# Two point-cloud passes that share their one-hots: made again, or stored and read back

## The chip, the cores and the metric

The kernel runs on one core of a Trainium2 chip. The metric is the device time of one execution in microseconds. The engines are named as in the profile: PE (TensorE), PEld (its weight loads), DVE (VectorE), ACT (ScalarE), POOL (GpSimd) and SP (SyncE, which only issues transfers here).

## The reference, cut to what matters

The block takes `x` (8, 32, 512) and `ctx_4096` (8, 512, 512) and adds three things to `x` in turn: a graph attention over the 512 points of each batch, a binary-weight attention, and a gated feed-forward layer. Nearly all of the time is in the first:

```python
inds_sorted = _sorted_indices(coords.transpose(0, 2, 1))   # 4 orders per batch
inds_list = [_window_inds(s) for s in inds_sorted]         # windows of K = 10 in each order
g1 = _get_graph_features(f0, inds_list, perm1, W_lin1, b_lin1)
h1 = _lrelu(_instance_norm(jnp.einsum('oc,bnkc->bonk', W_conv1, g1), (2, 3)))
feats1 = h1.max(axis=-1)
g2 = _get_graph_features(feats1.transpose(0, 2, 1), inds_list, perm2, W_lin2, b_lin2)
...
# in _get_graph_features: neighbours minus centre, then attention over the 10 neighbours
scores = jnp.einsum('bihd,bjhd->bhij', qh, qh) / np.float32(np.sqrt(headdim))
attn = jax.nn.softmax(scores, axis=-1)
out = jnp.einsum('bhij,bjhd->bihd', attn, qh).reshape(B * N, k, total)
```

The four sorted orders depend on the coordinates alone, so both layers use the same ones.

## The kernel before, in words

The batch of 8 is cut into two halves of `BH = 4`. There are four passes, `PASSES = [(0, 0), (1, 0), (0, 1), (1, 1)]` as (half, layer): pass 0 and pass 1 are the first layer of the two halves, pass 2 and pass 3 the second layer. Each pass goes through the sorted positions in `STEPS = 43` steps of 12. In a step s

- POOL forms neighbours minus centre (`form_x`, L647, into `xq`) and, for the step two back, multiplies the exponentials by the reciprocal of their sum (`normalise`, L665, into `at`);
- PE adds a mask (L1120) and the scores (L1128), subtracts the maximum (L1136), transposes the attention of the step three back (L1148) and multiplies that of the step four back with the values (L1160);
- DVE takes the maximum (L1506, `mx`), the sum (L1510, `sm`), the reciprocal (L1517, `rs`), and for the step five back adds (L1530), collects statistics (L1538) and takes the maximum over neighbours (L1543);
- ACT takes the exponential (L859) and moves the transposed attention out of PSUM (L867).

SP loads for each step a window of the values from DRAM (`window_in`, L531, `val<-value_scratch`, 42 KB in passes 0 and 1, 84 KB in passes 2 and 3) into one of `SLOTS = 4` buffers. It waits for the product of the step four back, so it runs four steps ahead of the use.

The points are put into sorted order by PE, as a product with one-hot matrices. A group n is one tile of 128 points of one batch: `one_hots` (L1398, on DVE) compares `iota` with the ranks for each of the 4 orders, four instructions of 128x512 in fp16, and `sort` (L916, on PE) multiplies the features with the group, eight matmuls. The groups stand in `perm`, with 8 slots, group n in slot n % 8. There are 16 groups per pass: n = 0 to 15 for pass 0, 16 to 31 for pass 1, 32 to 47 for pass 2, 48 to 63 for pass 3. Groups 32 to 47 are the same matrices as 0 to 15, and 48 to 63 the same as 16 to 31, since only the half decides them.

The sorting for a pass is done in the pass before. In each pass the groups of the next are used on PE in steps 10 to 25 (`prepare` from step 7 on, `sort` from its j = 3 on). In passes 0 and 1 DVE makes them in steps 6 to 21, one group a step; those steps are the ones for which `sorting(p, t)` is true, and in them DVE's and PE's work of a step stands in another order (`late` in DVE's `step`, `close` on both engines): the sum and the reciprocal come last on DVE, with the one-hots between them, and PE's transposition comes after its products and its sort. In pass 0 SP stores each group of 16 to 31 to `perm_scratch` (`perm_out`, L505, 512 KB, in SP's iterations 9 to 24), and in pass 2 it reads them back (`perm_in`, L513, in iterations 0 to 7 and 12 to 19), where PE waits for `perm_in` instead of `onehot`. In DVE's `prepare` a 128x528 subtraction (L1410) comes in steps 15, 19, 23 and 27 of each pass but the last.

The order of instructions on each engine is written out by these loops; nothing reorders it.

Of the kernel before, what the change touches and what calls it, by code (L numbers as in the profile page):

```python
# [14 lines left out]
F16 = mybir.dt.float16  # L15
# [4 lines left out]
B, C, N = 8, 32, 512  # L20
BH = 4
HALVES = B // BH
M = 4
# [3 lines left out]
NT = N // 128  # L27
# [8 lines left out]
STEPS = -(-N // G)  # L36
NPAD = STEPS * G
# [63 lines left out]
def build(nc, d):  # L101
    ctx = ExitStack()
    with ctx:
# [13 lines left out]
        perm_dram = nc.dram_tensor("perm_scratch", (NT * BH, 128, M * N), F16, kind="Internal").ap()  # L117
# [74 lines left out]
        perm = take(2 * M * NT * N, F16).rearrange("p (s m r) -> p s m r", s=8, r=N)  # L192
# [105 lines left out]
        def sorting(p, t):  # L298

            return p < 2 and 6 <= t < 6 + NT * BH  # L300
# [25 lines left out]
        PREP = 33  # L326
        UNIT_AT = 21
# [93 lines left out]
        def _(sp):  # L421
# [79 lines left out]
            def perm_out(j):  # L501

                n = NT * BH + j
                sp.wait_ge(S["onehot"], n + 1)
                sp.dma_start(perm_dram[j], perm[:, n % 8, :, :].rearrange("p m r -> p (m r)"))\  # L505
                    .then_inc(S[f"perm_out{n % 8}"], 16)

            def perm_in(j):

                n = 3 * NT * BH + j  # L510
                sp.wait_ge(S["sorted_psum"], n - 7)
                sp.wait_ge(S[f"perm_out{n % 8}"], 32)
                sp.dma_start(perm[:, n % 8, :, :].rearrange("p m r -> p (m r)"), perm_dram[j])\  # L513
                    .then_inc(S[f"perm_in{n % 8}"], 16)
# [44 lines left out]
            for p in range(len(PASSES)):  # L559
                for t in range(STEPS):  # L560
                    window_in(p, t)
                    for j in range(NT * BH):
                        if p == 0 and t == 9 + j:
                            perm_out(j)
                        if p == 2 and t == (j if j < 8 else j + 4):
                            perm_in(j)
# [329 lines left out]
        def _(pe):  # L896
# [3 lines left out]
            def prepare(q, j):  # L900
# [4 lines left out]
                def sort(b, nt):  # L905

                    n = NT * (BH * q + b) + nt
                    if q < 3:
                        pe.wait_ge(S["onehot"], n + 1)
                    else:  # L910
                        pe.wait_ge(S[f"perm_in{n % 8}"], 16 * ((n - 3 * NT * BH) // 8 + 1))
# [290 lines left out]
        def _(dve):  # L1202
# [185 lines left out]
            def one_hots(q, j):  # L1388
# [5 lines left out]
                if NT * BH + 8 <= n < 2 * NT * BH + 8:  # L1394
                    dve.wait_ge(S[f"perm_out{n % 8}"], 16 * ((n - NT * BH) // 8))
# [185 lines left out]
            for p in range(len(PASSES)):  # L1581
# [5 lines left out]
                if p + 1 < 3:  # L1587
                    for j in range(NT * BH):
                        plan.setdefault(6 + j, []).append(lambda j=j: one_hots(p + 1, j))
# [34 lines left out]
```

## Time and profile before

| | |
|---|---|
| median of 3 runs | 645.09 us (639.55 to 645.85) |
| the profiled execution | 643.92 us, its span 642.1 us |
| granted clock of PE, mean | 0.912 |
| PE, DVE, ACT, POOL busy | 506.6, 514.7, 347.9, 381.9 us |
| DMA | 53.96 MB, mean 84 GB/s |
| `perm_scratch<-arena` (stores of groups) | 16 of 512 KB, 3.3 us to landing |
| `arena<-perm_scratch` (loads of groups) | 16 of 512 KB, 7.9 us to landing |

The span is that of the traced work; what lies around it makes the rest of the execution's time. Passes 0 to 3 begin (first maximum on DVE) at 135.2, 243.9, 360.0 and 470.9 us. Before that the sort keys are compared and ranked; after it come the last half's attention and feed-forward.

Busy times of the page are sums over the whole span. A stretch is to be read by the table of stretches (busy time of each engine, granted clock, traffic), and a step by the distance between two maxima (`mx`, L1506) on DVE, of which there is one a step.

### The profile page before, as it was taken

What the parts mean: (1) busy time and instruction counts of PE and PEld (TensorE: products, weight loads), DVE (VectorE), ACT (ScalarE), POOL (GpSimd) and SP (SyncE); (2) the same over time, 40 slices, a digit from 0 to 9 for tenths busy, and PEclk for the clock granted to TensorE, in tenths of its full rate; (3) what the DMA queues carried; (4) which work ended last, traced back from release to release, by engine and by line L of the source; (5) the groups of instructions that cost most, each with busy time, mean ns of one, the idle gap of its engine ahead of it and who ended that gap; (6) DMA issues with size and microseconds to landing.
All of it is one profiled execution on the core that took longest, in us unless ns stands there. A gap on an engine that the chain in (4) does not pass through costs nothing.

```text
span 642.1 us, 15852 instructions
## 1 busy us (share of the span) xinstructions
PE 506.6 (79%) x5255; PEld 317.7 (49%) x5260; DVE 514.7 (80%) x1721; ACT 347.9 (54%) x741; POOL 381.9 (59%) x453
## 2 busy tenths in 40 slices
PE   1867774658778978887897989999797888888967
PEld 1622331234344645444475555567564556555646
DVE  6886599949998668999765797897689789889851
ACT  7459894834665635444554465555444553644241
POOL 9330595155558768555776866786575977765000
PEclk9989996969999989899899889999886968978978
DMA  3101651133643540120045375716515411111000
GB/s 81 26 1 23 160 94 35 41 88 104 226 179 149 109 66 25 39 58 15 14 104 130 118 222 175 212 44 148 116 40 163 141 41 34 40 31 31 7 0 34
DMA packets 45353, 53.96 MB, mean 84 GB/s; under 512 B 8032, under 2 KB 34984, under 8 KB 45248
## 3 DMA queue, kind: packets, MB, share of 16 engines
q1 hardware_dynamic: 36108, 46.68, 27.0%
q10 hardware_dynamic: 8320, 6.19, 3.1%
q8 instruction: 42, 0.69, 0.5%
q0 software_dynamic: 848, 0.11, 0.2%
q14 instruction: 35, 0.29, 0.1%
HBM read 29.74 MB, written 15.56 MB: 71 GB/s over the span
## 4 chain that ended last, share of the span: by engine, by line
POOL 39%; issue 20%; DVE 14%; PE 10%; DMA 9%; SPq 4%; ACT 2%; POOLq 0%; ACTq 0%; DVEq 0%
POOL xq L647 20%; POOL at L665 16%; DMA value_scratch<-cen 5%; DVE arena L1377 4%; DVE arena L1398 2%; PE bank L1148 2%; SPq L405 2%; PE bank L1128 2%; DMA arena<-split_scratch 1%; PE bank L983 1%; PE bank L1160 1%; PE bank L1120 1%; PE bank L990 1%; POOL arena L682 1%; DMA chunk_scratch<-ys 1%
## 5 line engine op out<-in xcount | busy, mean ns | idle before, releaser
L665 POOL TENSOR_TENSOR at<-ex,rs 120x336 f32<-120x336 f32 x172 | 131.5, 765 | 142.6 <-DVE rs L1517 142.1
L647 POOL TENSOR_TENSOR xq<-arena 128x480 f16<-128x480 f32 x172 | 181.0, 1053 | 25.7 <-ACT arena L735 20.3
L859 ACT ACTIVATE ex<-bank 120x336 f32<-120x336 f32 x172 | 77.4, 450 | 179.2 <-PE bank L1136 88.4
L1506 DVE TENSOR_REDUCE mx<-bank 120x16 bf16<-120x336 f32 x172 | 84.9, 494 | 79.4 <-PE bank L1128 78.3
L1148 PE MATMUL bank<-ident,at 120*84 120x120 f32 x688 | 112.2, 290 | 36.5 <-POOL at L665 35.1
L1148 PEld LDWEIGHTS bank<-ident,at 120*84 120x84 f32 x688 | 74.6, 130 | 73.0 <-POOL at L665 66.3
L867 ACT COPY atT<-bank 84x480 f32<-84x480 f32 x172 | 95.1, 553 | 26.9 <-PE bank L1148 25.7
L1160 PE MATMUL bank<-atT,val 84*32 84x120 f32 (+1 forms) x1376 | 98.1, 297 | 6.6 <-ACT atT L867 3.4
L1128 PE MATMUL bank<-arena,xq 128*128 128x84 f16 x1376 | 92.3, 216 | 11.9 <-DMA arena<-arena 5.6
L1128 PEld LDWEIGHTS bank<-arena,xq 128*128 128x128 f16 x1376 | 79.3, 105 | 29.3 <-POOL xq L647 12.1
L1510 DVE TENSOR_REDUCE sm<-ex 120x16 f32<-120x336 f32 x172 | 84.7, 492 | 0.0
L1160 PEld LDWEIGHTS bank<-atT,val 84*32 84x32 f32 (+1 forms) x1376 | 53.3, 131 | 41.3 <-issue 35.4
L1120 PE MATMUL bank<-inner_mask,rows_ind 128*128 128x336 bf16 x168 | 57.8, 344 | 16.6 <-ACT ex L859 15.9
L836 ACT ACTIVATE bank<-bank 128x512 f32<-128x512 f32 x96 | 55.6, 579 | 9.6 <-PE bank L1079 9.6
L1079 PE MATMUL bank<-arena 128*128 (+1 forms) x187 | 47.3, 401 | 16.6 <-ACT bank L836 12.3
L1538 DVE BATCH_NORM_STATS2 bst<-ys 128x6 f32<-128x120 f32 (+1 forms) x258 | 59.0, 257 | 1.2
L1398 DVE TENSOR_SCALAR arena<-iota,ranks 128x512 f16<-128x512 f16 x192 | 59.3, 374 | 0.2 <-DVE ranks L1384 0.2
L1136 PE MATMUL bank<-mx,neg_ident 120*128 120x336 bf16 x172 | 58.4, 339 | 1.1 <-DVE mx L1506 1.1
L1530 DVE TENSOR_TENSOR ys<-bank,z 128x120 f32<-128x120 f32 (+1 forms) x172 | 57.3, 333 | 0.3 <-PE bank L1160 0.3
L1543 DVE TENSOR_REDUCE ymax<-ys 128x12 f32<-128x120 f32 (+1 forms) x172 | 55.5, 322 | 0.0
L916 PE MATMUL bank<-arena,fT 128*32 128x512 f16 x512 | 41.7, 402 | 12.6 <-DVE arena L1398 12.5
L622 POOL TENSOR_SCALAR arena<-arena,own 128x512 f32<-128x512 f32 x32 | 33.0, 1047 | 29.1 <-DMA arena<-split_scratch 29.1
(200 smaller groups left out, 660.1 us busy)
## 6 DMA issues: line engine op xcount, KB each, us to landing
perm_scratch<-arena SPq DMA_DIRECT2D x16, 512.0 KB, 3.3
arena<-perm_scratch SPq DMA_DIRECT2D x16, 512.0 KB, 7.9
val<-value_scratch SPq DMA_DIRECT2D x86, 84.0 KB
arena<-split_scratch SPq DMA_DIRECT2D x8, 512.0 KB, 5.5
val<-value_scratch SPq DMA_DIRECT2D x86, 42.0 KB
arena<-arena SPq DMA_DIRECT2D x48, 66.0 KB
value_scratch<-fT ACTq DMA_DIRECT2D x11, 256.0 KB, 4.7
value_scratch<-cen ACTq DMA_DIRECT2D x11, 256.0 KB, 5.1
```

What stands on the lines that cost most here:

```text
L647: ins = g.tensor_tensor(out, src, cen, ALU.subtract)
L665: g.tensor_tensor(by_head(at[0:ROWS, k, :]), by_head(ex[0:ROWS, k, :]), spread(heads(rs[0:ROWS, k, :]), SPAN), ALU.mult).then_inc(S["a_rea ...
L859: nc.scalar.activation(ex[0:ROWS, k, :], bank[k][0:ROWS, 0:BH * COLS], ACT.Exp, scale=HEAD_SCALE)\
L867: nc.scalar.copy(atT[:, k, :], bank[2 + k][0:COLS, 0:BH * ROWS]).then_inc(S["aT_sb"], 1)
L1120: nc.tensor.matmul(sc, rows_ind[:, :], msk, start=True, stop=False, skip_group_check=True)
L1128: ins = nc.tensor.matmul(sc[:, COLS * b:COLS * b + COLS], xq[:, k, ROWS * b:ROWS * b + 128], keys[par][:, b, a, :, G * t:G * t + SPAN], st ...
L1148: ins = nc.tensor.transpose(bank[2 + k][0:COLS, ROWS * b:ROWS * b + ROWS], at[0:ROWS, k, COLS * b:COLS * b + COLS], ident[0:ROWS, 0:ROWS])
L1160: ins = nc.tensor.matmul(bank[Y_BANK[k]][r:r + O, c:c + ROWS], val[:, s % SLOTS, O * b:O * b + O], atT[:, k, ROWS * b:ROWS * b + ROWS], st ...
L1398: ins = v.tensor_scalar(perm[:, n % 8, m, :], iota[:, :], ranks[:, r:r + 1], None, ALU.is_equal)
L1506: v.tensor_reduce(heads(mx[0:ROWS, k, :]), score_columns(k), AX.X, ALU.max).then_inc(S["mx_done"], 1)
L1510: v.tensor_reduce(heads(sm[0:ROWS, k, :]), by_head(ex[0:ROWS, k, :]), AX.X, ALU.add).then_inc(S["sum_done"], 1)
L1538: v.bn_stats(bst[:, g, bass.ds(t, 1), :], ys[:, k, ROWS * g:ROWS * g + real])
```

## The change

Groups 40 to 47, the last eight of pass 2, are no longer made in pass 1. The same matrices were made as groups 8 to 15 before pass 0 and are still in their slots when the pass begins. SP stores them in iterations 1 to 8 of pass 0, and loads them in iterations 12 to 19 of pass 1. DVE makes only groups 32 to 39 in pass 1, in steps 6 to 13, and steps 14 to 21 of pass 1 have the ordinary order. In pass 0 the one-hots of group n, for n = 16 to 23, now wait for the store of group n - 8, and in pass 1 those of 32 to 39 wait for a store as before. PE waits for `perm_in` from group 40 on. The scratch in DRAM grows from 16 to 24 groups.

```diff
+KEPT = 24
-        perm_dram = nc.dram_tensor("perm_scratch", (NT * BH, 128, M * N), F16, kind="Internal").ap()
+        perm_dram = nc.dram_tensor("perm_scratch", (KEPT, 128, M * N), F16, kind="Internal").ap()
         def sorting(p, t):
-            return p < 2 and 6 <= t < 6 + NT * BH
+            return p == 0 and 6 <= t < 6 + NT * BH or p == 1 and 6 <= t < 14
+        MADE = 3 * NT * BH - 8
             def perm_out(j):
-                n = NT * BH + j
+                n = 8 + j
                 sp.wait_ge(S["onehot"], n + 1)
                 sp.dma_start(perm_dram[j], perm[:, n % 8, :, :].rearrange("p m r -> p (m r)"))\
                     .then_inc(S[f"perm_out{n % 8}"], 16)
-            def perm_in(j):
-                n = 3 * NT * BH + j
+            def perm_in(i):
+                n = MADE + i
                 sp.wait_ge(S["sorted_psum"], n - 7)
-                sp.wait_ge(S[f"perm_out{n % 8}"], 32)
-                sp.dma_start(perm[:, n % 8, :, :].rearrange("p m r -> p (m r)"), perm_dram[j])\
+                sp.wait_ge(S[f"perm_out{n % 8}"], 48)
+                sp.dma_start(perm[:, n % 8, :, :].rearrange("p m r -> p (m r)"), perm_dram[i])\
                     .then_inc(S[f"perm_in{n % 8}"], 16)
                     for j in range(NT * BH):
                         if p == 0 and t == 9 + j:
-                            perm_out(j)
+                            perm_out(8 + j)
                         if p == 2 and t == (j if j < 8 else j + 4):
-                            perm_in(j)
+                            perm_in(8 + j)
+                    if p == 0 and 1 <= t < 9:
+                        perm_out(t - 1)
+                    if p == 1 and 12 <= t < 20:
+                        perm_in(t - 12)
                 def sort(b, nt):
-                    if q < 3:
+                    if n < MADE:
                         pe.wait_ge(S["onehot"], n + 1)
                     else:
-                        pe.wait_ge(S[f"perm_in{n % 8}"], 16 * ((n - 3 * NT * BH) // 8 + 1))
+                        pe.wait_ge(S[f"perm_in{n % 8}"], 16 * ((n - MADE) // 8 + 1))
             def one_hots(q, j):
-                if NT * BH + 8 <= n < 2 * NT * BH + 8:
-                    dve.wait_ge(S[f"perm_out{n % 8}"], 16 * ((n - NT * BH) // 8))
+                if 16 <= n < 40:
+                    dve.wait_ge(S[f"perm_out{n % 8}"], 16 * ((n - 8) // 8))
-                    for j in range(NT * BH):
+                    for j in range(NT * BH if p == 0 else 8):
                         plan.setdefault(6 + j, []).append(lambda j=j: one_hots(p + 1, j))
```

On DVE, step 14 of pass 1 (the first of the eight that lose their one-hots). Before, from the maximum `mx` of step 14 to that of step 15:

```order
L1506 TENSOR_REDUCE mx<-bank 120x16
L1530 TENSOR_TENSOR ys<-bank,z 128x120
L1538 BN_STATS bst<-ys 128x6
L1543 TENSOR_REDUCE ymax<-ys 128x12
L1510 TENSOR_REDUCE sm<-ex 120x16
L1398 TENSOR_SCALAR arena<-iota,ranks 128x512 x4
L1517 RECIPROCAL rs<-sm 120x16
L1506 TENSOR_REDUCE mx<-bank 120x16
```

Now, the same step (the changed file's line numbers are 6 higher here):

```order
L1512 TENSOR_REDUCE mx<-bank 120x16
L1516 TENSOR_REDUCE sm<-ex 120x16
L1536 TENSOR_TENSOR ys<-bank,z 128x120
L1523 RECIPROCAL rs<-sm 120x16
L1544 BN_STATS bst<-ys 128x6
L1549 TENSOR_REDUCE ymax<-ys 128x12
L1512 TENSOR_REDUCE mx<-bank 120x16
```

The four one-hots are gone from the step, and the sum and the reciprocal have moved ahead, the reciprocal from the last place to the fourth.

On SP, the start of pass 0, behind the last two stores of the first values (`ymax` is their staging buffer). Before:

```order
L411 DMA value_scratch<-ymax 16x4x128
L531 DMA val<-value_scratch 84x1x128 x9
L498 DMA arena<-FX 32x512 x2
L531 DMA val<-value_scratch 84x1x128
L505 DMA perm_scratch<-arena 128x2048
```

Now:

```order
L413 DMA value_scratch<-ymax 16x4x128
L533 DMA val<-value_scratch 84x1x128 x2
L507 DMA perm_scratch<-arena 128x2048
L533 DMA val<-value_scratch 84x1x128
L507 DMA perm_scratch<-arena 128x2048
L533 DMA val<-value_scratch 84x1x128
```

From the third window on, each stands behind one more 512 KB store, until the stores of the groups made in the pass follow in iteration 9.

On SP, iterations 12 and 13 of pass 1, where before only the replicas of the features (`arena<-F`) stood between the windows. Now:

```order
L533 DMA val<-value_scratch 84x1x128
L515 DMA arena<-perm_scratch 128x2048
L500 DMA arena<-F 32x512 x2
L533 DMA val<-value_scratch 84x1x128
L515 DMA arena<-perm_scratch 128x2048
```

One load of a group follows each window in iterations 12 to 19, ahead of the replicas where there are any (to iteration 15).

## Rows read from the trace of the kernel before

**Rows 1.** The page's head and its first part, whole span.
```profile
span 642.1 us, 15852 instructions
PE 506.6 (79%) x5255; PEld 317.7 (49%) x5260; DVE 514.7 (80%) x1721; ACT 347.9 (54%) x741; POOL 381.9 (59%) x453
```

**Rows 2.** The waits: total us, times, longest; SPq is SP's queue.
```profile
POOL at L665 <- DVE rs L1517: 142.1, 148, 3.6
...
SPq L531 <- PE bank L1160: 192.4, 110, 4.8
```

**Rows 3.** Timeline of DVE, steps 21 and 22 of pass 1: start, us, instruction.
```profile
302.52 0.44 DVE L1506 TENSOR_REDUCE mx<-bank 120x16 bf16<-120x336 f32 x1
...
303.97 1.39 DVE L1398 TENSOR_SCALAR arena<-iota,ranks 128x512 f16<-128x512 f16 x4
305.28 0.24 DVE L1517 RECIPROCAL rs<-sm 120x16 f32<-120x16 f32 x1
305.44 0.43 DVE L1506 TENSOR_REDUCE mx<-bank 120x16 bf16<-120x336 f32 x1
...
309.83 0.51 DVE L1506 TENSOR_REDUCE mx<-bank 120x16 bf16<-120x336 f32 x1 [2.86 <-PE bank L1128]
```

**Rows 4.** Table of stretches: window, us, busy of each engine, clock, DMA share, GB/s.
```profile
135.24:145.63 10.39, 9.01 (x88) 6.03 (x86) 6.13 (x18) 3.91 (x8) 7.74 (x9) 0.66 0.08 23
...
154.19:193.81 39.62, 29.80 (x384) 15.75 (x376) 38.97 (x134) 23.79 (x42) 22.60 (x26) 1.00 0.57 210
193.81:196.79 2.98, 2.02 (x31) 1.34 (x32) 1.52 (x7) 1.76 (x5) 2.83 (x4) 1.00 0.09 36
196.79:205.03 8.24, 7.67 (x113) 4.62 (x111) 7.30 (x25) 4.72 (x10) 6.41 (x8) 1.00 0.55 214
...
280.75:305.44 24.69, 18.09 (x235) 9.36 (x228) 24.41 (x83) 10.67 (x22) 13.91 (x16) 1.00 0.11 30
305.44:309.83 4.39, 3.42 (x31) 2.04 (x32) 1.53 (x8) 2.32 (x5) 3.44 (x4) 0.61 0.01 2
309.83:318.07 8.24, 7.66 (x113) 4.61 (x111) 7.30 (x25) 4.34 (x9) 5.81 (x7) 1.00 0.07 22
359.98:372.31 12.33, 10.65 (x133) 6.80 (x132) 11.25 (x38) 7.55 (x14) 10.15 (x13) 1.00 0.67 208
395.35:414.61 19.26, 18.80 (x242) 11.27 (x242) 17.44 (x58) 10.43 (x22) 15.25 (x17) 1.00 0.84 238
414.61:428.83 14.22, 13.49 (x169) 8.39 (x167) 13.38 (x45) 8.78 (x19) 10.96 (x13) 1.00 0.18 54
```

**Rows 5.** Line L1506 within 280.7:305.4, then within 309.8:318.0 (min/median/max ns).
```profile
L1506 DVE TENSOR_REDUCE mx<-bank x8: 437/439/443, 280.8 to 302.5; 120x16 bf16<-120x336 f32 x8
...
L1506 DVE TENSOR_REDUCE mx<-bank x4: 494/508/508, 309.8 to 316.6; 120x16 bf16<-120x336 f32 x4
```

**Rows 6.** Line L1398 (the one-hots) within 280.7:305.4.
```profile
L1398 DVE TENSOR_SCALAR arena<-iota,ranks x32: 339/342/602, 282.2 to 305.0; 128x512 f16<-128x512 f16 x32
```

**Rows 7.** Timeline of PE, the sorts in steps 22 and 23 of pass 1.
```profile
307.76 1.08 PE L916 MATMUL bank<-arena,fT 128*32 128x512 f16 x8
...
310.51 0.62 PE L916 MATMUL bank<-arena,fT 128*32 128x512 f16 x8
```

**Rows 8.** Timeline of SP's queue at the start of pass 0.
```profile
134.11 17.89 SPq L531 DMA_DIRECT2D val<-value_scratch  x9
```

**Rows 9.** Line L1398 within 144:194, the one-hots made in pass 0.
```profile
L1398 DVE TENSOR_SCALAR arena<-iota,ranks x64: 338/343/605, 147.1 to 193.4; 128x512 f16<-128x512 f16 x64
```

**Rows 10.** Stores (L505) and loads (L513): ns of issue, then each one's landing.
```profile
L505 SPq DMA_DIRECT2D perm_scratch<-arena x16: 454/462/486, 155.2 to 200.7; - x16
...
DMA to landing us min/median/max: 3.2/3.3/3.8
...
DMA to landing us min/median/max: 4.2/7.9/8.7
```

**Rows 11.** Line L1160 within 360:472: all that PE's products waited for.
```profile
  issue: 8.5, 44
```

## The prediction

> **What bounds the kernel now.** The page comes first: DVE is busy 514.7 us of a span of 642.1 and PE 506.6 [rows 1], so an average decides nothing and the stretch has to be read. Then the waits: POOL stood 142.1 us waiting for `rs`, the reciprocal that DVE writes at L1517 [rows 2]. DVE is therefore late in a part of the passes. The timeline of DVE shows which part: in step 21 of the second pass (pass 1) it starts the maximum at 302.52, the four one-hots at 303.97, the reciprocal at 305.28 and the next maximum at 305.44, with no idle time anywhere [rows 3]. A step is 2.92 us and DVE is its bound; the four one-hots take 305.28 - 303.97 = 1.31 us of it.
>
> The table of stretches shows this for all of them. Steps 14 to 21 of pass 1 take 24.69 us, with DVE busy 24.41 of it, PE 18.09 and POOL 13.91 [rows 4]; eight maxima are in it [rows 5], so it is eight steps, 3.09 us each, and 32 one-hots [rows 6]. Step 22, the first without one-hots, takes 4.39 us at a granted clock of 0.61 [rows 4], 2.86 of them DVE's wait for PE's scores at L1128 [rows 3]. Steps 23 to 26 take 8.24 us together, four maxima [rows 4, 5], 2.06 each. The first pass does the same: step 22 takes 2.98 us at clock 1.00, steps 23 to 26 again 8.24 us [rows 4]. These nine steps, 14 to 22 of pass 1, are what the change is worth: 24.69 + 4.39 = 29.08 us before.
>
> **What is removed.** Eight groups of four one-hots in steps 14 to 21 of pass 1, that is 8 x 1.31 = 10.5 us of DVE. That is the upper end, since nothing but DVE bounds these steps. What is late next is read from the steps that already have no one-hots. Steps 23 to 25 still hold sorts on PE and one of the 128x528 subtractions at L1410, which comes every fourth step; so the piece of four steps is what steps 15 to 18 and 19 to 22 become: 2 x 8.24 = 16.48 us. One of the four (26) has no sort, while all of the new ones have. That difference is bounded by the third pass, which sorts without making one-hots: 19.26 us for eight steps with sorts, 2.41 each, and 14.22 for six of which four have them, 2.37 each [rows 4]. I take nothing for it.
>
> The step at which the order of DVE's and PE's work goes back to normal moves from 22 to 14. It cost 4.39 us in pass 1 and 2.98 in pass 0. I carry the 4.39 over, as it was in the same pass. Sum: 4.39 + 16.48 = 20.87 us after, 29.08 - 20.87 = **8.2 us saved**. If steps 15 to 22 went at the third pass's pace instead (2.41, with a wider output per step, so slower than this pass has to be), 4.39 + 19.26 = 23.65 and 5.4 us are saved: the lower end of the same mechanism.
>
> The excess of 4.39 - 2.98 = 1.41 us in step 22 is the clock. The eight sort matmuls at L916 took 1.08 us there and 0.62 three microseconds later [rows 7]; 1.08 against 0.62 is what one of the two levels, 1.2 and 2.4 GHz, makes of them. PE had been idle in part of each step before (18.09 busy of 24.69). The Trainium skill, "TensorE: Matmul & The Clock Gate", section "HAM oscillation — how this bites in real kernels", says that an engine that keeps pausing drops to the slow clock. By that rule the dip, with half as many pausing steps ahead of it, would not move but go, and 9.6 us would be saved.
>
> **What is added, at the start of pass 0.** Eight stores of 512 KB, one in each of SP's iterations 1 to 8, between the value windows. SP issues the first of its nine windows at 134.11 [rows 8], the one-hots that reuse the slots begin at 147.1 [rows 9]. The eight groups stored were made before the pass, so SP waits for none of them. A store took 0.46 us of SP and landed in 3.2 to 3.8 us at one store per step [rows 10]. Now one_hots(1, j) in step 6 + j waits for the store issued in iteration 1 + j. The first three stores follow right on the first windows, some 11 us before 147.1; from the fourth on there are five steps between, two at the 1.73 us of the pass's first six (10.39 us [rows 4]) and three at 2.92 us, 12.2 us. Both are longer than 3.8 and than the 8.7 us of the slowest load [rows 10]. Cost nothing. SP's 8 x 0.46 = 3.7 us lie in its waiting for PE, 192.4 us in all [rows 2]; if that cover were gone, a window would be issued 0.46 us later, four steps before its use.
>
> Do the stores slow the engines or the windows? Pass 0 with stores, 210 GB/s over steps 9 to 22, has the same steps as pass 1 without: 8.24 us for four steps at 214 GB/s and 8.24 at 22 GB/s [rows 4]. So the traffic costs nothing where steps are 2.06 us. Shorter steps have had it too: the third pass loads one permutation in each of its first steps, six of which take 12.33 us, at 208 GB/s, loads landing in 4.2 to 8.7 us, and the products at L1160 are held by "issue" alone, no DMA, in passes 2 and 3 [rows 4, 10, 11]. Cost: 0. At most, if a step can't be shorter than its traffic, 554 KB at the 238 GB/s of the fullest stretch [rows 4], 2.3 us against 1.73, that is 6 x 0.6 = 3.6 us.
>
> **What is added in pass 1.** Eight loads in iterations 12 to 19, each six steps ahead of its sort in steps 18 to 25. Six steps of 2.06 are 12.4 us against 8.7. Their release is a sort two steps back on PE, so SP isn't held. PE now waits for the load where it waited for DVE. Cost 0. If a load took longer than 12.4 us, the excess would be paid about once, then the stream keeps its distance: 1 to 3 us. The next user, pass 2, waits for a third store of each slot that is more than 100 us old.
>
> The profiled execution took 643.92 us, the median of the runs is 645.09, 1.2 above. 643.92 - 8.2 = 635.7, and from the median 636.9. I predict **636**.
>
> **Rivals.**
> - *The dip goes.* PE pauses in eight steps instead of 16 before the order changes, its clock stays at the upper level, and step 14 takes 2.98 us as in pass 0: 9.6 us saved, 634.3. For it: pass 0 had 16 such steps and no dip. Against: pass 1 did dip, at clock 0.61 [rows 4].
> - *Part of it is given back.* PE pauses elsewhere and dips there, at 1.41 us a step, or the steps keep the third pass's pace, or a load is late: 2 to 5 us saved, 639 to 642. For it: the clock differs between the two first passes without a difference in the work. Against: two identical pieces of 8.24 us.
> - *Nothing changes*: the one-hots' time was slack, or the later steps wait for something fixed in time. 644. Against it: DVE without idle time, and no outside input in this stretch.
> - *Slower: the value windows come late.* Each window now stands behind a 512 KB copy on SP's queue in 16 more iterations. A window is issued four steps ahead, so with a landing time of L no step is shorter than L / 4. Over six steps at 1.73 and eight at 2.06 the cost is 3.5L - 26.9 us. At the 8.7 us of the slowest load that is 3.6, still 4.6 saved. The point from which it decides is L = 10.0 us; at L = 12, 15.1 us are lost and the kernel takes 651. Against it: the landings of 8.7 us at most, and products that no transfer held [rows 10, 11]. The Trainium skill, "DMA: Bandwidth & Descriptors", section "Queues, rings and completion order", says that each engine takes the descriptors of SP's ring in order, which is what makes such a queue possible; the longer landing of the loads (7.9 us median, against 3.3 for stores) fits it.
>
> **How the numbers follow.** About 1% (6.4 us) is what a measurement of this kernel tells from no change. The 8.2 us case has a chance of 0.48, the dip going 0.22, part given back 0.17, no change 0.06, slower 0.07. Of the first two, 0.08 may end under 1%, as the runs before spread over 6 us (639.55 to 645.85) and the gain's lower end is 5.4. So faster 0.62, same 0.31 (0.08 + 0.17 + 0.06), slower 0.07. The range: from the lowest run less 9.6, 630, to 643, which takes in the given-back case.
>
> **What would show it.** In the profile after: eight one-hot steps of 2.92 us in pass 1 instead of 16; steps 15 to 22 in two pieces of about 8.24 us; the low clock at step 14 or nowhere; no wait of DVE's one-hots in pass 0 on the stores and none of L916 on `perm_scratch`; landings of the stores in the first steps under 9 us. The prediction is wrong if PE's L1160 waits for `val`, or if the steps after 14 don't go below 2.9 us.

## The result, and the profile after

The changed kernel takes 635.41 us (median of 12 runs, 630.91 to 641.14), the kernel before 644.36 us in the same comparison (12 runs, 639.55 to 648.26). The ratio is 0.9866, with a 95% interval of 0.9832 to 0.9899, which is 8.6 us less (6.5 to 10.8). Forecast were 636 us and 8.2 us saved. The page of the changed kernel, head and first part:

```profile
span 629.1 us, 15852 instructions
PE 492.0 (78%) x5255; PEld 309.7 (49%) x5260; DVE 504.6 (80%) x1689; ACT 347.7 (55%) x741; POOL 382.4 (61%) x453
```

DVE has 1689 instructions instead of 1721 [rows 1] and 10.1 us less work. The profiled execution took 630.91 us, the fastest of the 12, and 13.0 us less than the profiled one of before. Not all of that is the change, as the table of stretches and the second table below show.

The table of stretches of the changed kernel (window, length, busy time of PE, PEld, DVE, ACT and POOL, granted clock, DMA share, GB/s): steps 0 to 5 of pass 0, and of pass 1 steps 6 to 13, 14 to 22 and 23 to 26.

```profile
134.56:144.95 10.39, 9.21 (x88) 6.12 (x86) 6.13 (x17) 3.91 (x8) 7.53 (x9) 0.64 0.50 190
...
254.50:279.48 24.98, 20.98 (x219) 11.49 (x212) 24.63 (x85) 12.48 (x24) 13.73 (x16) 0.93 0.24 65
279.48:299.77 20.29, 18.21 (x270) 11.04 (x270) 16.30 (x58) 11.99 (x27) 17.05 (x19) 1.00 0.68 217
299.77:308.01 8.24, 7.69 (x113) 4.69 (x112) 7.30 (x26) 4.79 (x10) 6.97 (x9) 1.00 0.09 25
```

Steps 14 to 22 took 24.69 + 4.39 = 29.08 us [rows 4] and take 20.29 now: **8.79 us saved in nine steps**. Of these, 4.39 - 2.98 = 1.41 us are the low clock in step 22 of the profiled execution of before (2.98 is what such a step takes at the full clock), and 7.38 us the rest. DVE is busy 16.30 of the 20.29 us, PE 18.21, POOL 17.05: PE and POOL have come up to the front. The eight steps ahead of them still have their one-hots and DVE busy 24.63 of 24.98. The opening of pass 0 takes its 10.39 us as before [rows 4], with 190 GB/s of traffic where there were 23.

The chain behind those steps is read best on PE. In its timeline, the end of step 18 (with a sort) and then of step 26 (without):

```profile
291.88 0.41 PE L1166 MATMUL bank<-atT,val 84*32 84x120 f32 x8
292.11 0.62 PE L922 MATMUL bank<-arena,fT 128*32 128x512 f16 x8
292.66 0.32 PE L1126 MATMUL bank<-inner_mask,rows_ind 128*128 128x336 bf16 x1
...
306.94 0.41 PE L1166 MATMUL bank<-atT,val 84*32 84x120 f32 x8
307.28 0.32 PE L1126 MATMUL bank<-inner_mask,rows_ind 128*128 128x336 bf16 x1
```

In step 18 the mask of the next scores starts 0.78 us after the products, behind the sort; in step 26, 0.34 us after them. PE does not pause in between, so it is the bound there. The distances between the maxima on DVE in steps 14 to 22 are 2.98, 2.59, 1.59, 2.54, 1.94, 2.59, 1.59, 2.54 and 1.93 us; without a sort the 1.94 is 1.52 (step 26).

The transfers, from the same trace: the stores (all 24) and the six loads issued within 280 to 300 us, and what PE's products waited for within 134 to 155 us, while the stores ran.

```profile
L507 SPq DMA_DIRECT2D perm_scratch<-arena x24: 457/463/1122, 134.8 to 200.0; - x24
...
DMA to landing us min/median/max: 3.3/3.5/5.1
```

```profile
L515 SPq DMA_DIRECT2D arena<-perm_scratch x6: 402/404/575, 282.2 to 293.1; - x6
...
DMA to landing us min/median/max: 4.5/5.8/7.0
```

```profile
  issue: 1.0, 5
  ACT atT L873: 0.3, 1
```

Stores landed in at most 5.1 us (3.8 before), the eight loads in pass 1 in at most 7.0, and no product waited for a value window. DVE's one-hots in pass 0 waited for no store, and PE's sorts in pass 1 for no load.

**Where the time went, in one table.** Times in us between the first maxima on DVE of the steps named; "ends" is the sum of the last ten steps of passes 0, 1 and 2 and of all from pass 3 on. The three rows of the change are three executions in different comparisons.

| kernel | pass 0 begins | pass 0, 0-5 | pass 0, 6-22 | pass 1, 0-5 | pass 1, 6-13 | pass 1, 14-22 | ends | span |
|---|---|---|---|---|---|---|---|---|
| before | 135.2 | 10.39 | 51.16 | 11.90 | 24.98 | 29.08 | 254.3 | 642.1 |
| the change | 134.6 | 10.39 | 51.16 | 11.89 | 24.98 | 20.29 | 250.8 | 629.1 |
| the change again | 134.7 | 10.40 | 52.55 | 12.29 | 25.00 | 20.28 | 255.7 | 636.6 |
| the change, third | 134.6 | 10.39 | 51.16 | 11.90 | 26.16 | 20.29 | 255.5 | 635.1 |
| order only | 134.5 | 10.39 | 52.48 | 11.89 | 26.66 | 32.90 | 251.7 | 645.6 |
| old order kept | 134.4 | 10.80 | 52.30 | 11.90 | 26.63 | 21.24 | 250.6 | 632.9 |
| stores only | 133.8 | 9.94 | 52.26 | 11.89 | 24.97 | 29.03 | 259.6 | 646.5 |
| no loads | 134.8 | 10.39 | 51.16 | 11.89 | 24.92 | 21.38 | 255.2 | 634.9 |
| half sorts | 133.8 | 10.40 | 51.13 | 11.89 | 26.16 | 20.50 | 254.1 | 634.1 |
| late loads | 134.7 | 10.84 | 52.25 | 11.89 | 24.97 | 23.86 | 253.4 | 637.8 |
| stores twice | 134.2 | 10.39 | 51.15 | 11.90 | 26.66 | 20.28 | 250.2 | 631.3 |
| all sixteen | 136.2 | 10.39 | 51.15 | 12.47 | 21.34 | 19.57 | 256.8 | 632.8 |
| sixteen, tighter | 137.8 | 10.39 | 51.16 | 11.89 | 22.98 | 19.58 | 259.1 | 637.8 |
| sixteen, ACT's stores | 137.1 | 10.39 | 51.18 | 11.90 | 21.34 | 19.58 | 250.2 | 626.5 |

Inner stretches with the same work agree within 0.1 us from kernel to kernel, unless the low clock fell into other steps of them. Steps 0 to 5 of pass 0 took 10.39 us at a mean granted clock of 0.62 to 0.68, 10.80 and 10.84 at 0.58 (old order kept, late loads) and 9.94 at 0.86 (stores only). Steps 6 to 22 took 51.16 at 1.00 and 52.2 to 52.6 at 0.96 or 0.97. The ends differ by 4.9 us between three profiles of the same kernel, which is why the steps, not the spans, decide the questions here. Of the 13.0 us between the two profiled executions, 8.8 are the nine steps and 3.5 the ends.

### The profile page after: what moved, and what is told of

It reads as the page before. It is cut to its first block, busy times and chain, and to the rows that moved or that the text cites. A ratio compares the mean times of both kernels' runs of the same rounds, so it can differ in the third digit from the quotient of the medians.

```text
span 629.1 us, 15852 instructions
## 1 busy us (share of the span) xinstructions
PE 492.0 (78%) x5255; PEld 309.7 (49%) x5260; DVE 504.6 (80%) x1689; ACT 347.7 (55%) x741; POOL 382.4 (61%) x453
## 4 chain that ended last, share of the span: by engine, by line
POOL 47%; issue 23%; DVE 15%; PE 7%; SPq 4%; DMA 3%; ACT 1%; POOLq 1%; DVEq 0%
POOL xq L653 25%; POOL at L671 20%; DVE arena L1383 4%; DVE arena L1404 2%; SPq L407 2%; DMA arena<-split_scratch 1%; PE bank L989 1%; PE bank L996 1%; POOL arena L688 1%; DMA chunk_scratch<-ys 1%; PE bank L1134 1%; PE bank L1154 1%; DVE arena L1341 1%; DVE arena L1344 1%; DVE arena L1342 1%
## 5 line engine op out<-in xcount | busy, mean ns | idle before, releaser
L653 POOL TENSOR_TENSOR xq<-arena 128x480 f16<-128x480 f32 x172 | 181.9, 1058 | 25.7 <-ACT arena L741 20.3
L1154 PE MATMUL bank<-ident,at 120*84 120x120 f32 x688 | 109.3, 284 | 34.6 <-POOL at L671 33.0
L1154 PEld LDWEIGHTS bank<-ident,at 120*84 120x84 f32 x688 | 72.5, 127 | 68.1 <-POOL at L671 61.8
L1166 PE MATMUL bank<-atT,val 84*32 84x120 f32 (+1 forms) x1376 | 94.9, 289 | 9.4 <-ACT atT L873 5.1
L1134 PE MATMUL bank<-arena,xq 128*128 128x84 f16 x1376 | 90.2, 213 | 12.6 <-DMA arena<-arena 5.6
L1134 PEld LDWEIGHTS bank<-arena,xq 128*128 128x128 f16 x1376 | 77.9, 103 | 28.1 <-POOL xq L653 10.8
L1166 PEld LDWEIGHTS bank<-atT,val 84*32 84x32 f32 (+1 forms) x1376 | 51.6, 127 | 43.0 <-issue 36.0
L1085 PE MATMUL bank<-arena 128*128 (+1 forms) x187 | 45.5, 388 | 17.1 <-ACT bank L842 12.6
L922 PE MATMUL bank<-arena,fT 128*32 128x512 f16 x512 | 41.4, 400 | 13.5 <-DVE arena L1404 13.4
L1404 DVE TENSOR_SCALAR arena<-iota,ranks 128x512 f16<-128x512 f16 x160 | 48.7, 373 | 0.2 <-DVE ranks L1390 0.2
```

Of the source, the lines that this page charges most:

```text
L653: ins = g.tensor_tensor(out, src, cen, ALU.subtract)
L1134: ins = nc.tensor.matmul(sc[:, COLS * b:COLS * b + COLS], xq[:, k, ROWS * b:ROWS * b + 128], keys[par][:, b, a, :, G * t:G * t + SPAN], st ...
L1154: ins = nc.tensor.transpose(bank[2 + k][0:COLS, ROWS * b:ROWS * b + ROWS], at[0:ROWS, k, COLS * b:COLS * b + COLS], ident[0:ROWS, 0:ROWS])
L1166: ins = nc.tensor.matmul(bank[Y_BANK[k]][r:r + O, c:c + ROWS], val[:, s % SLOTS, O * b:O * b + O], atT[:, k, ROWS * b:ROWS * b + ROWS], st ...
L1404: ins = v.tensor_scalar(perm[:, n % 8, m, :], iota[:, :], ranks[:, r:r + 1], None, ALU.is_equal)
```

## The experiments

The theory: the one-hots bind DVE and with it steps 14 to 21 of pass 1, and taking them out is what pays; the transfers are covered. The rivals: the new order of those steps pays; the transfers cost something that the gain hides. The diffs show the lines that matter; counts and thresholds that follow from them are left out.

### The order alone, and the one-hots alone

Order only, on the kernel before:

```diff
-            return p < 2 and 6 <= t < 6 + NT * BH
+            return p == 0 and 6 <= t < 6 + NT * BH or p == 1 and 6 <= t < 14
```

> The kernel before with the ordinary order of DVE's and PE's work in steps 14 to 21 of pass 1, all one-hots still made there. Theory (the 1.31 us of one-hots bind these steps): DVE's work per step is unchanged, so steps 14 to 22 stay at 28 to 30 us and the time is that of before, within 1 us. Rival (the order is what pays): steps 14 to 22 fall toward the 20.3 us of the change, several us gained. Second rival: the old order was there for a reason, and without it the reciprocal of the step stands behind or ahead of the one-hots so that POOL waits; then these steps grow by up to 0.5 us each, 4 us slower.

Measured: 648.2 us against 642.6, ratio 1.0061 (1.0028 to 1.0095), so slower by 0.6%. The nine steps took 32.90 us, and DVE was busy all of it:

```profile
283.74:316.64 32.90, 23.50 (x270) 13.11 (x270) 32.90 (x89) 12.78 (x27) 17.06 (x19) 0.84 0.08 23
```

A step has gone from 2.92 to 3.71 us with the same instructions. The timelines of DVE and POOL in one step show why (start, us). Below them stand the first and the second of its four one-hots by themselves, and all 29 of the stretch (shortest, median and longest in ns):

```profile
297.39 2.29 DVE L1398 TENSOR_SCALAR arena<-iota,ranks 128x512 f16<-128x512 f16 x4
299.60 0.49 DVE L1506 TENSOR_REDUCE mx<-bank 120x16 bf16<-120x336 f32 x1
...
297.21 0.75 POOL L665 TENSOR_TENSOR at<-ex,rs 120x336 f32<-120x336 f32 x1 [1.93 <-DVE rs L1517]
297.93 1.07 POOL L647 TENSOR_TENSOR xq<-arena 128x480 f16<-128x480 f32 x1
```

```profile
L1398 DVE TENSOR_SCALAR arena<-iota,ranks x1: 727/727/727, 297.4 to 297.4; 128x512 f16<-128x512 f16 x1
...
L1398 DVE TENSOR_SCALAR arena<-iota,ranks x1: 1115/1115/1115, 298.0 to 298.0; 128x512 f16<-128x512 f16 x1
...
L1398 DVE TENSOR_SCALAR arena<-iota,ranks x29: 335/344/1117, 285.2 to 312.9; 128x512 f16<-128x512 f16 x29
```

The four one-hots take 2.29 us instead of 1.39 [rows 3], and two of them are held. The first takes 727 ns beside POOL's product at L665, the second 1115 ns beside the 1.07 us instruction at L647; the other two take their usual 340. Each held one ends 0.15 us after POOL's instruction does (298.12 after 297.97, 299.15 after 299.00). In the old order only one of the four is held, 598 ns beside the end of L647 (the longest of the stretch is 602 [rows 6]). The 0.90 us by which the four have grown covers the 0.79 by which the step has. The Trainium skill, "SBUF — State Buffer", section "Who interferes with whom", says that a DVE `tensor_scalar` in a 2-port mode and a GpSimd instruction share a port pair, and that the one that comes second blocks for the whole of the other. This trace agrees: both one-hots that start beside a running POOL instruction end just behind it.

So the rival falls: the order alone gains nothing. Steps 14 to 21 grew from 24.69 to 31.40 us, and step 22, in which the order no longer changes, fell from 4.39 to 1.50. The second one holds in that the old order has a use, but the loss is larger than the 0.5 us a step expected and of another kind. POOL does wait longer for the reciprocal (1.93 us in the step shown, 1.18 in that of [rows 3]), but DVE has no idle time, so that wait follows from the longer step: the one-hots are held up.

The change with the old order:

```diff
-            return p == 0 and 6 <= t < 6 + NT * BH or p == 1 and 6 <= t < 14
+            return p < 2 and 6 <= t < 6 + NT * BH
```

> The change with the old order kept in steps 14 to 21 of pass 1 (sum and reciprocal last on DVE, transposition last on PE), the one-hots gone. Theory (removing DVE's work is what pays): steps 14 to 22 fall from 29.1 us to between 20.3 and 23, so 6 to 9 us gained against before. Rival (the order pays): these steps stay near 29 us less one-hots that were never the bound, under 3 us gained. In the old order the reciprocal comes last, so I expect a step of about 2.3 us rather than 2.06: 22 us for the nine.

Measured: 635.0 us against 642.6, ratio 0.9899 (0.9845 to 0.9952). The nine steps:

```profile
281.57:302.81 21.24, 19.01 (x266) 10.85 (x260) 16.85 (x58) 12.23 (x27) 16.74 (x20) 1.00 0.62 208
```

29.08 - 21.24 = 7.84 us come with the one-hots alone: 6.31 in steps 14 to 21 (18.38 us) and 1.53 in step 22, which took 2.86 us without the low clock that made it 4.39. Another 0.95 us comes from the order once they are gone. The order alone costs 3.8 us while they are there. The theory stands.

### The stores, the loads, and twice the stores

Stores only, built on the change: no loads in pass 1, all one-hots made, old order, so it is the kernel before with eight stores more.

```diff
-            return p == 0 and 6 <= t < 6 + NT * BH or p == 1 and 6 <= t < 14
+            return p < 2 and 6 <= t < 6 + NT * BH
-        MADE = 3 * NT * BH - 8
+        MADE = 3 * NT * BH
-                n = MADE + i
+                n = MADE - 8 + i
-                    if p == 1 and 12 <= t < 20:
-                        perm_in(t - 12)
-                    for j in range(NT * BH if p == 0 else 8):
+                    for j in range(NT * BH):
```

> The kernel before with the eight stores of 512 KB added in iterations 1 to 8 of pass 0, nothing else: all one-hots made in pass 1, no loads there. Theory (the stores are covered): pass 0 takes its 108 us, its first six steps 10.4 us, time within 1 us of before. Rival (stores delay the value windows): PE's products wait, pass 0 grows by 2 to 5 us. It also gives a second profile of steps 14 to 22 of pass 1 as they were: if the low clock at step 22 belongs to the work, it is there again (4.39 us); if it is chance, step 22 takes 2.98.

Measured: 643.6 us against 642.6, ratio 0.9987 (0.9949 to 1.0025): no effect that can be measured. The profiled execution, 648.4 us, was the longest of its ten, with 259.6 us in the ends. In pass 0 no engine waited for a store or a window. Steps 0 to 5 took 9.94 us, the next 17 steps 52.26, of which 1.1 is one step of 3.96 us in place of 2.91, with the low clock in it. Steps 14 to 22 of pass 1:

```profile
281.76:310.79 29.03, 21.49 (x267) 11.39 (x260) 25.93 (x90) 12.99 (x27) 17.35 (x20) 0.94 0.10 25
```

Step 22 took 4.35 us at a granted clock of 0.61, after 4.39 at 0.61 in the kernel before. Two profiles out of two have the low clock there.

The change without the loads:

```diff
-                    if p == 1 and 12 <= t < 20:
-                        perm_in(t - 12)
-                    else:
-                        pe.wait_ge(S[f"perm_in{n % 8}"], 16 * ((n - MADE) // 8 + 1))
+                    elif n >= 48:
+                        pe.wait_ge(S[f"perm_in{n % 8}"], 16 * ((n - 48) // 8 + 1))
```

> The change without its eight loads in pass 1: PE sorts pass 2's groups 40 to 47 from what still stands in the slots (groups 32 to 39), so the sorted rows of two batches are the wrong ones. Theory (the loads are covered): steps 14 to 22 of pass 1 take 20.3 us as with them, within 0.3. Rival (the loads cost something through queue or port): these steps fall by 0.5 us or more.

One execution, 636.7 us. Step 14, then steps 15 to 22:

```profile
280.60:284.67 4.07, 3.11 (x30) 1.79 (x31) 1.53 (x7) 2.32 (x5) 3.44 (x4) 0.66 0.10 25
284.67:301.98 17.31, 16.40 (x241) 10.08 (x239) 14.76 (x51) 9.83 (x22) 13.62 (x15) 0.98 0.13 36
```

Steps 15 to 22 take 17.31 us, and in the change 20.29 - 2.98 = 17.31. The loads cost nothing. The nine steps were expected within 0.3 us of 20.3 and came at 21.38: step 14 took 4.07 us at a granted clock of 0.66, where the change had 2.98.

Each store issued twice, the second to another scratch, and DVE waiting for both:

```diff
+                if j < 8:
+                    sp.dma_start(perm_twice[j], perm[:, n % 8, :, :].rearrange("p m r -> p (m r)"))\
+                        .then_inc(S[f"perm_out{n % 8}"], 16)
```

> The change with each of its eight stores at the start of pass 0 issued twice, the second to a scratch of its own (1 MB per step instead of 0.5, and the one-hots wait for both). In the change the stores landed in 3.3 to 5.1 us. Theory (the stores are covered, with room): landings of 6 to 10 us and pass 0 starts to suffer only where a value window lands later than four steps, 7.4 us; I expect pass 0's first six steps to stay at 10.4 us or grow by up to 2 us, the pass at 108 to 111 us. The slower rival of the prediction puts the point at which the windows' landing decides at 10 us; if PE's products wait for the windows here, that mechanism exists, if not, it lies further off.

Measured: 635.1 us against 644.4, ratio 0.9871 (0.9787 to 0.9954), that of the change. Steps 0 to 5 stayed at 10.39 us, with 326 GB/s of traffic. The landings of the nine stores to `perm_scratch` issued within 134 to 160 us, and what PE's products waited for in that time:

```profile
DMA to landing us min/median/max: 3.8/4.7/5.9
```

```profile
  issue: 1.1, 6
  ACT atT L877: 0.4, 2
```

Expected were landings of 6 to 10 us, measured 5.9 at most. Twice the stores did not bring the landing near the 10 us at which the prediction's slower rival would decide. The landing of a value window itself stands in no row; at this traffic no product waited for one.

### Where the loads' distance ends

```diff
-                    if p == 1 and 12 <= t < 20:
-                        perm_in(t - 12)
+                    if p == 1 and 16 <= t < 24:
+                        perm_in(t - 16)
```

> The change with the loads issued in iterations 16 to 23 of pass 1 instead of 12 to 19, two steps ahead of their sorts. The loads of the change landed in 4.5 to 7.0 us and two steps take 4.1 us. Theory (a load that lands after its use holds PE once, and then the stream keeps its distance or is late again each time since SP waits for PE): at most 1 to 3 us for the first, and if SP's release hangs on PE's progress, each later step up to 2.5 us longer: steps 14 to 22 take 22 to 32 us. If it stays at 20.3, the six steps of distance are far more than needed.

Measured: 637.3 us against 644.4, ratio 0.9906 (0.9863 to 0.9949). The sorts (L922) that waited for a load, their weight loads (PEld) and the matmuls themselves (PE): total us, times. Then the landings of the eight loads, and step 21 in the table of stretches:

```profile
  PEld bank L922: 4.4, 4
  PE bank L922: 3.4, 4
```

```profile
DMA to landing us min/median/max: 3.5/4.3/5.9
```

```profile
300.70:303.83 3.13, 3.13 (x31) 1.75 (x30) 1.60 (x6) 1.01 (x2) 1.74 (x2) 0.53 0.34 106
```

PE's matmuls waited at four of the eight sorts, 3.4 us in all (the waits of the weight loads lie beside these and do not add to them): 0.41 and 1.94 us in steps 19 and 20, and 0.57 and 0.48 later on. Steps 19 to 21 took 2.76, 4.06 and 3.13 us instead of 2.59, 1.59 and 2.54, and the nine steps 23.86: 3.6 us lost. Step 21 had no wait for a load, but a granted clock of 0.53 after them, and PE busy all through. Step 24 lost another 0.8 us. So this wait, which the trace of the change does not show, exists once the distance is two steps, and the low clock behind it is part of its price.

### What a sort costs

Half the matmuls for groups 40 to 47:

```diff
-                    for part in range(2):
+                    for part in ((0,) if 40 <= n < 48 else range(2)):
```

> The change with four matmuls per group instead of eight for groups 40 to 47 (the low half of the features is left out for them). The change's steps 18 and 22 of pass 1 took 1.94 us where step 26, without a sort, took 1.52. Theory (PE is the bound of every fourth step, and the sort's 0.55 us stand in it): with half the matmuls these two fall to 1.6 to 1.75 us each, the other steps stay, nine steps 19.7 to 20.0 us. Rival (something else, such as ACT's copies, makes the 1.94): they stay at 1.94.

One execution, 635.9 us. On PE, step 18:

```profile
292.51 0.41 PE L1166 MATMUL bank<-atT,val 84*32 84x120 f32 x8
292.74 0.40 PE L922 MATMUL bank<-arena,fT 128*32 128x512 f16 x4
293.07 0.32 PE L1126 MATMUL bank<-inner_mask,rows_ind 128*128 128x336 bf16 x1
```

Steps 18 and 22 took 1.75 and 1.73 us instead of 1.94 and 1.93, as the theory had it; step 21 fell too, from 2.54 to 2.33, where the theory had it stay. The nine steps took 20.50, above the 19.7 to 20.0 expected, since step 14 took 3.76 at a clock of 0.74; steps 15 to 22 are 20.50 - 3.76 = 16.74 against 17.31. Up to step 18 this kernel runs the instructions of the change, so the low clock in step 14 is no effect of the edit.

### All sixteen groups

The first half's other eight groups are stored too, while they are made, and loaded in iterations 0 to 7 of pass 1:

```diff
-KEPT = 24
+KEPT = 32
                 replica_in(0, i)
+                if i % 2:
+                    perm_out(i // 2)
+                    if p == 1 and t < 8:
+                        perm_in(t)
-                    for j in range(NT * BH if p == 0 else 8):
+                    for j in range(NT * BH if p == 0 else 0):
```

> All sixteen groups of the first half kept: groups 0 to 7 are stored while DVE makes the sixteen ahead of pass 0 (group 8 waits for the store of group 0), and loaded in iterations 0 to 7 of pass 1; no one-hots in pass 1 at all, ordinary order throughout. Theory: steps 6 to 14 of pass 1 (27.96 us in the change) go to a first step of about 4.1 with the normalising of pass 0's output and eight of about 2.2: 21 to 22 us, 5 to 7 us gained over the change, 13 to 16 against before, if the stretch ahead of pass 0 does not grow. Rival: there DVE's one-hots are the path, and a store that lands 3.3 us or more after the group is made holds group 8: pass 0 starts 1 to 5 us later, and the gain over the change falls to 1 to 5 us. Second rival: the loads in steps 0 to 7 together with the replicas delay something, as they did not in pass 2.

Measured: 634.0 us against 642.6, ratio 0.9853 (0.9804 to 0.9901). Steps 6 to 22 of pass 1 took 40.91 us instead of 45.27, 4.4 us less, where 5 to 7 were expected. And pass 0 began at 136.2 instead of 134.6, as the first rival has it. DVE ahead of pass 0, group 13 of the one-hots:

```profile
120.88 1.14 DVE L1408 TENSOR_SCALAR arena<-iota,ranks 128x512 f16<-128x512 f16 x4 [1.14 <-DMA perm_scratch<-arena]
```

These waits (2.05 us for groups 13 to 15) looked like the cause, so the stores were put behind one replica each:

```diff
-                if i % 2:
-                    perm_out(i // 2)
+                if i < 8:
+                    perm_out(i)
```

> All sixteen groups kept, with SP's stores of groups 0 to 7 behind one replica each instead of two. With two, SP needed 1.85 us per store while DVE makes a group in 1.05, groups 13 to 15 waited 2.05 us for the stores and pass 0 began 1.6 us later. Theory: no wait of the one-hots on a store ahead of pass 0, pass 0 begins within 0.5 us of the change's 134.6, steps 6 to 22 of pass 1 take 41 us against 45.3 in the change: 4 us gained over the change, some 12.5 against before. Rival: the gain is given back at the start of pass 1 (steps 0 to 5 took 12.5 against 11.9) and in the ends of the passes, and the time is the change's within 1 us.

Measured: 635.0 us against 642.1, ratio 0.9889 (0.9850 to 0.9927); the change in the same rounds, with this expectation:

> The change once more, on the same chip and in the same rounds as the version that keeps all sixteen. It should take 0.982 to 0.991 of before, and its steps 14 to 22 of pass 1 20.3 us, with the low clock not in them; if the ends of the passes differ from the first profile by 1 us or more each, that is the spread of one execution and no effect of any edit.

The change took 636.8 us, ratio 0.9898 (0.9848 to 0.9947), nine steps 20.28 us. The expectation of the tighter version missed: its one-hots no longer waited for a store, but pass 0 began at 137.8, 1.6 us later still. PE's first scores wait for the heads of the keys (`arena<-arena`), sixteen transfers that SP issues after the replicas and the stores. The wait and SP's queue in this version:

```profile
PE bank L1138 <- DMA arena<-arena: 8.8, 1, 8.8
```

```profile
118.15 5.18 SPq L500 DMA_DIRECT2D arena<-FX  x8
123.87 11.78 SPq L407 DMA_DIRECT2D arena<-arena  x16
```

In the change the heads are issued from 120.16 us; here from 123.87, 3.7 us later, and pass 0 begins 3.3 us later than the 134.6. The wait is 5.6 us in the change and 8.8 here. In the version before this one the heads were issued from 121.65, 1.5 us later than in the change, and pass 0 began 1.6 us later, which fits SP's queue there too, rather than the wait of the one-hots. In the change SP has room here, as it stands idle from 115.39, behind the replicas, to 120.16; in these two versions the eight stores use that up and 1.5 to 3.7 us more. In all of them the first maximum of pass 0 comes 2.2 to 2.5 us after SP has issued the last head. Last, the eight stores issued by ACT, with SP left as in the change:

```diff
+            def early_out(n):
+                act.wait_ge(S["onehot"], n + 1)
+                nc.scalar.dma_start(perm_dram[n], perm[:, n, :, :].rearrange("p m r -> p (m r)"))\
+                    .then_inc(S[f"perm_out{n}"], 16)
             for j in range(4, PREP):
+                if j in (5, 10):
+                    for n in range(4 * (j // 10), 4 * (j // 10) + 4):
+                        early_out(n)
                 prepare(0, j)
```

> All sixteen groups kept, with the stores of groups 0 to 7 issued by ACT (four ahead of its first batch, four behind it) instead of SP. In the two versions before, SP's stores ahead of pass 0 pushed its sixteen head transfers, which pass 0 waits for: they ended 1.4 and 3.3 us later than in the change and pass 0 began 1.6 and 3.2 us later. Theory (SP's queue is the path ahead of pass 0): with SP as in the change, pass 0 begins at 134.6 us, within 0.5; ACT idled 0.73 and 0.82 us between batches there, which takes up most of four issues of 0.4. Steps 6 to 22 of pass 1 take 41 to 42.6 us against 45.3, so 3 to 4 us gained over the change. Rival: ACT's issues or the extra traffic delay the sorting instead, and pass 0 begins 1 us or more later again.

> The change a third time, as the measure for the version that keeps all sixteen with ACT's stores, in the same rounds on the same chip. 0.984 to 0.991 of before; pass 0 begins at 134.6 us, steps 14 to 22 of pass 1 take 20.3 us (21.4 if the clock is low in step 14).

Measured: 633.1 us with ACT's stores, ratio 0.9837 (0.9795 to 0.9879), and the change 635.6, ratio 0.9866 (0.9813 to 0.9920), both against 644.55. Steps 6 to 22 took 40.92 us, as expected. Pass 0 began at 137.1, not at 134.6: the expectation missed. SP issues the same sixteen replicas, and needs 17.9 us for them instead of 10.1. Its queue in this version, and then in the change:

```profile
104.56 17.89 SPq L500 DMA_DIRECT2D arena<-FX  x16
122.57 12.35 SPq L407 DMA_DIRECT2D arena<-arena  x16
```

```profile
105.30 10.09 SPq L500 DMA_DIRECT2D arena<-FX  x16
120.16 12.22 SPq L407 DMA_DIRECT2D arena<-arena  x16
```

The 2.4 us by which the heads start later are the 2.5 by which pass 0 does. What slows SP's issues while ACT's eight 512 KB stores are under way was not tried. Keeping all sixteen gains 4.4 us in steps 6 to 22 of pass 1 in two of its three forms and 2.7 in the tighter one, where step 7 took 3.12 us instead of 1.50 (granted clock 0.85 over steps 6 to 13), and loses 1.6 to 3.3 us ahead of pass 0. What is left, about 2 us, is in the medians (633.1 against 635.6) but not outside the intervals, so it is not shown to beat the change.

## Why the prediction was right, and where it was not

- **DVE bounds steps 14 to 21 of pass 1.** Right: 7.84 us of the 8.79 come with the one-hots alone (old order kept), and the order alone gives nothing. Of the 7.84, though, 1.4 are the low clock that step 22 had in the profile of before and not in that one.
- **Steps 15 to 22 become two pieces of 8.24 us.** Off in size: 17.31 us against 16.48. The failed step is "I take nothing for it", the sort that step 26 lacks. In pass 1 the step of that kind takes 1.94 us with a sort and 1.52 without; the 0.42 us stand in it twice, 0.83 in all, which is the whole difference. Half the matmuls gave back 0.19 and 0.20 us of it. The bound that the prediction took, 2.41 against 2.37 us a step in pass 2, could not show this: both are means over a pattern of four unequal steps, and the second is taken over one and a half patterns with a single step of that kind without a sort. Step for step the same trace has a price. These are the first maxima of steps 22 and 23 (with the sort in step 22) and of steps 26 and 27 (no sort in step 26) of pass 2, before:

```profile
414.61 0.51 DVE L1506 TENSOR_REDUCE mx<-bank 120x16 bf16<-120x336 f32 x1 [0.62 <-PE bank L1128]
416.87 0.51 DVE L1506 TENSOR_REDUCE mx<-bank 120x16 bf16<-120x336 f32 x1 [0.23 <-PE bank L1128]
...
424.17 0.51 DVE L1506 TENSOR_REDUCE mx<-bank 120x16 bf16<-120x336 f32 x1 [0.62 <-PE bank L1128]
426.12 0.50 DVE L1506 TENSOR_REDUCE mx<-bank 120x16 bf16<-120x336 f32 x1
```

  They are 2.26 and 1.95 us apart, 0.31 less without the sort; twice that, 0.62 us, would have been the term.
- **The step of the transition carries its 4.39 us along.** Wrong in the change's three profiles, where step 14 took 2.98 each time; that was the rival to which 0.22 was given. The sum was 20.87, the measured 20.29: 0.83 too little for the sorts and 1.41 too much for the clock nearly cancel, so the agreement of 8.2 forecast and 8.8 measured is partly luck. The mechanism behind the rival isn't shown: without the loads and with half the sorts step 14 took 4.07 and 3.76 at a low clock (0.66 and 0.74), so the dip can stand there. Of the seven profiles with the work of the change in step 14, apart from the loads, five took 2.98 or 2.99 us and two had the dip. In pass 0's step 22 it came in four of the fourteen profiles (4.40 in the second of the change) and not in the others (2.98 in the first). So it isn't shown that the change took the 1.41 us away.
- **The stores in pass 0 cost nothing.** Right, to the precision of the runs: 0.9987 (0.9949 to 1.0025) with them alone, and still nothing with twice as many. The bound of 3.6 us, by which a step can't be shorter than its traffic at 238 GB/s, has no hold: with twice the stores these six steps took 10.39 us at 326 GB/s.
- **The loads in pass 1 cost nothing, six steps ahead.** Right: 17.31 us with and without. At two steps ahead they cost 3.6 us. The "1 to 3 us, paid about once" was meant for a load that takes over 12.4 us at six steps' distance, which no run had. At two steps it was paid twice, 2.35 us and after three sorts without a wait 1.05 us, and the low clock came on top.
- **Slower by late value windows.** Did not come: the longest landing of a store was 5.1 us against the 10.0 us from which it would decide, and PE's products waited for no transfer. Two rows are read too wide in the working, without a consequence: [rows 11] cover pass 2 alone (in pass 3 the products waited for no transfer either), and the 210 GB/s are those of steps 9 to 21.
- **Part given back.** Not by the change: its ends differ by 4.9 us between three executions, in both directions from the kernel before's.

## What to carry to other kernels

Where an engine has no idle time in some steps and waits in the like steps next to them, the price of taking work off it is the difference between the two kinds of step, not the work's own duration: 10.5 us of one-hots were worth 7.4, or 8.8 with the low clock of one step. Check that the like steps hold the same work on the engine that is next in line, here the sort on PE; and compare step with step of a repeating pattern, since means over unlike pieces of it hid 0.31 us a step here. A transfer added to a queue is free only where the queue is not itself the path: eight stores within the steps cost nothing, eight more like them ahead of the first pass, in front of transfers that PE waits for or beside them on another queue, cost 1.6 to 3.3 us.

## What the runs showed of the hardware

- An fp16 one-hot of 128x512 on DVE takes 342 ns, 727 ns when it starts beside a 0.75 us instruction of POOL and 1115 ns beside one of 1.07 us; it then ends 0.15 us behind POOL's. An order written so that they mostly miss each other was worth 0.79 us a step.
- The clock of PE falls in some executions in a given step and not in others: step 22 of pass 0 took 2.98 us (granted clock 1.00) or 4.40 (0.57) with the same instructions, and the ends of the passes vary by 5 us. Only the inner steps, which agree within 0.1 us where no low clock falls in them, can tell apart effects under 1%.
- Value windows and stores together ran at 326 GB/s while six steps of 1.73 us kept their time, with stores of 512 KB landing in 3.8 to 5.9 us.
- SP's issue of sixteen 64 KB transfers took 10.1 us, and 17.9 us while ACT's queue carried eight transfers of 512 KB. This was not expected, and its cause is open.
